# First unit's last tap on DVE, the second stage begun beside the end of the first, head biases loaded behind the seventh piece of expert weights

**Profile.** One profiled execution on the slowest core, in us unless ns is written; L12 is line 12 of the kernel. 1 busy time (PEld: TensorE's weight loads), 2 busy tenths in 40 slices (PEclk: granted clock), 3 DMA queues, 4 the chain that ended last, 5 costly groups with the idle time before them and its releaser, 6 DMA issues. The chain is left out here.

```text
span 747.7 us, 13583 instructions
## 1 busy us (share of the span) xinstructions
PE 649.0 (87%) x4278; PEld 554.3 (74%) x4278; DVE 483.9 (65%) x1245; ACT 397.5 (53%) x1084; POOL 246.9 (33%) x445
## 2 busy tenths in 40 slices
PE   0898768977888888699999999999999999999554
PEld 0676558966777776588899998889888988988332
DVE  6599534666777775123327425386788669989996
ACT  2554226645788788334435223634583368467654
POOL 3377733435777775514440001000200011111211
PEclk9999979997999999899999999999999999999855
DMA  8500012210100100030000000000000000000001
GB/s 322 198 1 0 1 33 40 39 28 8 21 15 14 20 13 8 10 111 0 1 1 1 1 1 1 0 1 1 1 1 0 1 9 15 1 2 1 22 0 43
DMA packets 30501, 18.50 MB, mean 25 GB/s; under 512 B 23854, under 2 KB 28526, under 8 KB 30062
## 3 DMA queue, kind: packets, MB, share of 16 engines
q1 hardware_dynamic: 30446, 17.80, 8.2%
HBM read 16.22 MB, written 1.57 MB: 24 GB/s over the span
## 5 line engine op out<-in xcount | busy, mean ns | idle before, releaser
L564 PE MATMUL PS<-WD,G 128*128 128x192 f32 x960 | 164.4, 327 | 0.0
L564 PE MATMUL PS<-X,WU 128*128 128x512 f32 (+1 forms) x720 | 155.6, 368 | 4.1 <-DMA wg<-in_wg 2.7
L564 PEld LDWEIGHTS PS<-WD,G 128*128 128x128 f32 x960 | 155.8, 190 | 1.0
L1101 ACT ACTIVATE G<-PS,cols 128x512 f32<-128x512 f32 (+1 forms) x144 | 88.1, 616 | 124.3 <-PE PS L564 122.6
L564 PEld LDWEIGHTS PS<-X,WU 128*128 128x128 f32 x720 | 121.3, 190 | 28.6 <-ACT G L1101 3.7
L1072 ACT ACTIVATE E<-PS,nmC 128x128 f32<-128x128 f32 x192 | 67.3, 397 | 0.9 <-DVE nmC L1489 0.9
L2043 POOL TENSOR_TENSOR E<-E,rdC 128x512 f32<-128x512 f32 x48 | 48.6, 1039 | 30.1 <-DVE rdC L1495 30.1
L1281 DVE SCALAR_TENSOR_TENSOR cv<-x,cols,cv 128x512 f32<-128x512 f32 x80 | 45.6, 642 | 4.9 <-ACT cv L990 4.9
L1281 DVE SCALAR_TENSOR_TENSOR H<-PS,comb,H 128x192 f32<-128x192 f32 x64 | 24.0, 409 | 37.8 <-PE PS L564 37.7
L2128 POOL TENSOR_SCALAR rsF<-rsF 128x1 f32<-128x1 f32 x16 | 5.4, 339 | 128.6 <-ACT q2F L1226 128.6
L564 PE MATMUL PS<-cv,wpw 128*128 128x256 f32 x128 | 30.9, 397 | 19.4 <-POOL cv L1996 19.4
(11 more groups left out here) (261 smaller groups left out, 1374.3 us busy)
## 6 DMA issues: line engine op xcount, KB each, us to landing
raw<-in_w_ffn SPq DMA_DIRECT2D x32, 120.0 KB, 2.6
WD<-in_w_ffn SPq DMA_DIRECT2D x1, 2880.0 KB, 15.3
x<-in_x0b SPq DMA_DIRECT2D x1, 1572.0 KB, 8.0
rows<-in_rows SPq DMA_DIRECT2D x1, 1314.0 KB, 10.7
out<-H SPq DMA_DIRECT2D x3, 384.0 KB, 2.6
MIX<-in_w_in SPq DMA_DIRECT2D x1, 1024.0 KB, 5.6
x<-in_x1b SPq DMA_DIRECT2D x1, 786.0 KB, 9.7
x<-in_x0a SPq DMA_DIRECT2D x1, 524.0 KB, 3.3
```

What stands on the lines that cost most here:

```text
L564: return nc.tensor.matmul(o, l, r, start=start, stop=stop, **kw)
L1101: act.activation(q["G"][:, m, 0:size * T], up_bank(m)[:, 0:size * T], ACT.Gelu, bias=cols[:, HB + w * HCH + m:HB + w * HCH + m + 1]).then_ ...
```

**Starting point.**

- time, median of 3 runs: 752.67 us (752.63 to 753.51)
- the profiled execution: 750.02 us, span 747.7 us
- busy, share of the span: PE 87%, PEld 74%, DVE 65%, ACT 53%, POOL 33%
- stage A, stage B in the trace: 0 to 96 us, from 96 us on
- TensorE waiting for GpSimd's cv, once: 19.4 us
- TensorE waiting for DVE's znC, once: 4.8 us
- TensorE waiting for ScalarE's kTB, longest of 3: 4.7 us
- granted clock, 20 to 80, 97 to 110, 110 to 114, 114 to 150 us: 1.00, 0.69, 1.00, 0.95

**Computes.**

```python
# stage A: convolution over time, pointwise product, FFT, layer norm
h = jax.lax.conv_general_dilated(transpose(x), w_dw, padding='SAME', feature_group_count=192) + b_dw  # 7 taps
h = jax.nn.relu(jnp.einsum('od,bds->bos', w_pw[:, :, 0], h) + b_pw)
h = max_over_pairs_in_time(h)                      # 256 -> 128 steps
y = jnp.real(jnp.fft.fft2(h))
h = (y - mu) * jax.lax.rsqrt(var + EPS) * gamma + beta
# stage B: h + attention(layernorm(h)), one head of width 192
...
# stage C: attention of 12 heads of width 16, weights in_w, biases in_b (the head biases)
# stage D: feed-forward block and four experts on their gates (the expert weights)
# stages E, F: a recurrent (wkv) block and a quantised gated block
```

**Modification.** In stage A the first unit's last tap is added by DVE in place of GpSimd, right behind DVE's taps; DVE's first tap waits for one of ScalarE's two tiles instead of both; `cols` is loaded first. The statistics, the power and the normalisation of stage B's first row move one to two steps forward. DVE and GpSimd count up their first phase semaphore inside the loop, after the last pooling and the last tap, and no longer at its end; three small tile groups that they still use then are placed where stage B writes nothing; the wait for stage B's zeroed tiles moves from ahead of the stage to its first scores. The six loads of the head biases go from behind the second piece to behind the seventh.

```diff
@@ -307,6 +307,9 @@
                 ("st", [128, 6]), ("mv", [128, 2]), ("rs", [128, n_rs]), ("zn", [128, 256]))}
 
 
+        st = [sb(f"stA{i}", [128, 6]) for i in range(4)]
+        mv = [sb(f"mvA{i}", [128, 2]) for i in range(4)]
+        rs = [sb(f"rsA{i}", [128, 2]) for i in range(4)]
         Bm = dict(wqk=sb("wqk", [128, 2, 384]), wv=sb("wv", [128, 2, C]), **normed_rows("B", 2))
         mem = ExitStack()
         scope.append(mem)
@@ -319,9 +322,6 @@
         hp = [sb(f"hp{i}", [128, 2, T]) for i in range(4)]
         hT = [sb(f"hT{i}", [128, 2, T]) for i in range(4)]
         Z = [sb(f"Z{i}", [128, 2 * C]) for i in range(2)]
-        st = [sb(f"stA{i}", [128, 6]) for i in range(4)]
-        mv = [sb(f"mvA{i}", [128, 2]) for i in range(4)]
-        rs = [sb(f"rsA{i}", [128, 2]) for i in range(4)]
         A = dict(lt0=lt0, lt1=lt1, x0=x0, x1=x1, wpw=wpw, fd=fd, fs=fs, cv0=cv0, cv1=cv1, hp=hp, hT=hT, Z=Z, yn=yn, st=st, mv=mv, rs=rs)
         scope.pop().close()
 
@@ -466,9 +466,10 @@
 
             eng.wait_ge(s[f"in_w{u.slot}"], u.v // 2 * 16 + 16 if isinstance(u.v, int) else (u.v - u.slot) * 8 + 16)
 
-        def phase_end(eng, name, k):
-
-            eng.drain().then_inc(s["phase_" + name], 1)
+        def phase_end(eng, name, k, marked=False):
+
+            if not marked:
+                eng.drain().then_inc(s["phase_" + name], 1)
             for n in ("pe", "act", "dve", "pool"):
                 eng.wait_ge(s["phase_" + n], k)
 
@@ -477,9 +478,9 @@
         def _(sp):
             def load(dst, name, sem):
                 sp.dma_start(dst, d[name]).then_inc(s[sem], 16)
+            load(cols[:, :], "cols", "in_x0")
             load(A["x0"][:, 0:2], "x0a", "in_x0")
             load(A["x1"][:, 0:2], "x1a", "in_x0")
-            load(cols[:, :], "cols", "in_x0")
             sp.dma_start(A["wpw"][:, 0, 0:C], d["wpw"][:, 0, :]).then_inc(s["in_pw"], 16)
             for p in range(2):
                 r = slice(64 * p, 64 * p + 64)
@@ -516,6 +517,8 @@
                 for g in range(3):
                     sp.dma_start(Cm["wo"][64 * (g % 2):64 * (g % 2) + 64, g // 2, :],
                                  d["woC"].rearrange("(j x) g n -> g j x n", x=32)[g, :, 0:HD, :]).then_inc(s["in_C"], 16)
+            def head_biases():
+
                 sp.wait_ge(s["qk_packed"], 3)
                 for first, at in ((QB, (0, 64, 128)), (KB, (256, 320, 192))):
                     bias = d["cols"].rearrange("(j x) n -> n j x", x=32)[first:first + 3, :, 0:HD]
@@ -530,7 +533,7 @@
                 after(sp, "w_lo", u, back=2)
                 sp.dma_start(raw[u.slot][:, :, :], w_ffn[:, :, bass.ts(u.v, PIECE)]).then_inc(s[f"in_w{u.slot}"], 16)
 
-            pipelined(sp, B, 2, 2, [(load_piece, 0), (only(1, head_weights), 0)])
+            pipelined(sp, B, 2, 8, [(load_piece, 0), (only(1, head_weights), 0), (only(6, head_biases), 0)])
             ended(2)
             pipelined(sp, B, 2, 2, [(lambda u: load_piece(shifted(u)), 0)])
             ended(3)
@@ -639,6 +642,8 @@
                 q, k = m_["qT"][u.slot], m_["kT"][u.slot]
                 after(pe, "b_qk", u)
                 after(pe, "b_exp", u, back=1)
+                if u.lo == 0:
+                    pe.wait_ge(s["padded"], 15)
                 mm(PS[:, 3, 0:T], q[:, 0, :], k[:, 0, :], True, False)
                 mm(PS[:, 3, 0:T], q[:, 1, :], k[:, 1, :], False, True).then_inc(s["b_scored"], 1)
 
@@ -655,7 +660,6 @@
                     .then_inc(s["b_attended"], 1)
 
             pe.wait_ge(s["in_B"], 80)
-            pe.wait_ge(s["padded"], 15)
             c = Cm
 
             def c_turn(u):
@@ -986,7 +990,7 @@
             def a_tap(u):
                 after(act, "pointwise", u, back=2, per=2)
                 act.activation(a["cv0"][u.slot][:, :, :], a["x0"][:, u.v, :, 0:S], ACT.Identity,
-                               bias=col("b_dw", 0), scale=cols[:, TAP:TAP + 1])
+                               bias=col("b_dw", 0), scale=cols[:, TAP:TAP + 1]).then_inc(s["tap0"], 1)
                 act.activation(a["cv1"][u.slot][:, :], a["x1"][:, u.v, 0:S], ACT.Identity,
                                bias=col("b_dw", 1), scale=cols[:, TAP + TAPS:TAP + TAPS + 1]).then_inc(s["tap0"], 1)
 
@@ -1300,16 +1304,25 @@
             def a_taps(u):
                 if u.lo == 2:
                     dve.wait_ge(s["in_x"], 32)
-                after(dve, "tap0", u)
                 for k in range(1, TAPS - 1):
-                    if k > 1:
+                    if k == 1:
+                        after(dve, "tap0", u, per=2, k=1)
+                    else:
                         after(dve, "tap_a", u, per=TAPS - 2, k=k - 1)
                     stt(a["cv0"][u.slot][:, :, :], a["x0"][:, u.v, :, k:k + S], cols[:, TAP + k:TAP + k + 1],
                         a["cv0"][u.slot][:, :, :], ALU.mult, ALU.add).then_inc(s["tap_a"], 1)
-                    if k > 1:
+                    if k == 1:
+                        after(dve, "tap0", u, per=2)
+                    else:
                         after(dve, "tap_b", u, per=TAPS - 2, k=k - 1)
                     stt(a["cv1"][u.slot][:, :], a["x1"][:, u.v, k:k + S], cols[:, TAP + TAPS + k:TAP + TAPS + k + 1],
                         a["cv1"][u.slot][:, :], ALU.mult, ALU.add).then_inc(s["tap_b"], 1)
+                if u.lo == 0:
+                    after(dve, "last_product", u)
+                    after(dve, "tap_a", u, per=TAPS - 2)
+                    tt(a["cv0"][0][:, :, :], a["cv0"][0][:, :, :], a["lt0"][:, :, :], ALU.add).then_inc(s["last_tap"], 1)
+                    after(dve, "tap_b", u, per=TAPS - 2)
+                    tt(a["cv1"][0][:, :], a["cv1"][0][:, :], a["lt1"][:, :], ALU.add).then_inc(s["last_tap"], 1)
 
             def a_pool(u):
                 for p in range(2):
@@ -1360,13 +1373,18 @@
 
             def b_first(u):
 
+                if u.v == B // 2 - 4:
+                    b_stats(Unit(0, 0, 0))
                 if u.v == B // 2 - 2:
-                    b_stats(Unit(0, 0, 0))
+                    b_norm(Unit(0, 0, 0))
+
+            def a_mark(u):
+
                 if u.v == B // 2 - 1:
-                    b_norm(Unit(0, 0, 0))
-
-            pipelined(dve, B // 2, 2, 2, [(a_stats, 4), (b_first, 4), (a_taps, 1), (a_norm, 4), (a_pool, 2)])
-            phase_end(dve, "dve", 1)
+                    dve.drain().then_inc(s["phase_dve"], 1)
+
+            pipelined(dve, B // 2, 2, 2, [(a_stats, 4), (b_first, 4), (a_taps, 1), (a_norm, 4), (a_pool, 2), (a_mark, 2)])
+            phase_end(dve, "dve", 1, marked=True)
 
 
             m_ = Bm
@@ -1988,6 +2006,8 @@
                     .then_inc(s["b_rstd"], 1)
 
             def a_last_tap(u):
+                if u.lo == 0:
+                    return
                 cv0, cv1 = a["cv0"][u.slot][:, :, :], a["cv1"][u.slot][:, :]
                 after(pool, "last_product", u)
                 after(pool, "tap_a", u, per=TAPS - 2)
@@ -1996,11 +2016,16 @@
                 pool.tensor_tensor(cv1, cv1, a["lt1"][:, :], ALU.add).then_inc(s["last_tap"], 1)
 
             def b_first(u):
-                if u.v == B // 2 - 2:
+                if u.v == B // 2 - 3:
                     b_rstd(Unit(0, 0, 0))
 
-            pipelined(pool, B // 2, 2, 2, [(a_rstd, 4), (a_last_tap, 1), (a_affine, 4), (b_first, 4)])
-            phase_end(pool, "pool", 1)
+            def a_mark(u):
+
+                if u.v == B // 2 - 1:
+                    pool.drain().then_inc(s["phase_pool"], 1)
+
+            pipelined(pool, B // 2, 2, 2, [(a_rstd, 4), (a_last_tap, 1), (a_mark, 1), (a_affine, 4), (b_first, 4)])
+            phase_end(pool, "pool", 1, marked=True)
             m_ = Bm
 
             def pack_heads():
```

**Effect.** Faster: a run takes 2.3% less time than it did.

The kernel after takes 736.25 us (735.11 to 736.99, four runs) against 753.09 us (752.63 to 755.60, four runs) of the kernel before: a ratio of 0.9768, interval 0.9742 to 0.9795, or 16.8 us less. The profiled execution took 736.77 us, its span is 734.8 us.

A forecast was written before the change was run, and what follows sets the result against it. TensorE's three waits bound the kernel, and from the last on every stage follows the one before; removing 6.5 + 4.5 + 5.7 = 16.7 us of 752.67 gives 736 us, 8 times in 10 within 732 to 742.

The forecast's parts named there:

- The start: First unit's last tap to DVE: TensorE starts near 12.7, not 19.38, 6.7 us earlier; some 6.5 us stay.
- The seam: First to second stage: zTB copy at about 91, not 96.19; second unit still waits for DVE and GpSimd; 4.5 us.
- The head biases: Six loads moved behind the seventh piece: TensorE's wait for the third piece goes, 4.7 us, plus 1 us of clock.
- The larger loss: First stage: DVE's extra 1.1 us mostly absorbed by its idle time, so of 6.7 us some 6.5 stay.
- 1 us of clock: After TensorE's wait for the third piece: it restarts slower; without the wait 1 us is gained.
- The sum: Whole kernel: 6.5 + 4.5 + 5.7 = 16.7 us off 752.67, giving 736 us.
- The way to the other side: Strongest case against a gain: three losses of 5, 7 and 6 us, ending near 754 us; slower given 0.02.
- the biases would stall the eighth piece: Second stage's weight loads: the moved bias loads delay the eighth piece instead, by 5 us.
- the transform's matrices would not have landed: First stage's start: the earlier start is eaten by waiting for loads of the transform's matrices, 7 us.
- the seam would leave the clock low: Between first and second stage: TensorE stays at its lower clock for another 6 us.

The follow-up runs named there:

- the same 23 runs of before: The kernel before, unchanged, run 23 more times beside the follow-up experiments: median 752.29 us, between 749.49 and 755.47 us.

**Why the prediction was right.**

The main cause of the 16.8 us: TensorE, on which everything behind depends, lost three waits in the first 120 us, and each was worth about what the trace before shows for it. Together they put stage C's first products 16.48 us earlier (166.93 to 150.45). Each part alone, put into the kernel before, made it 4.5 (the start), 5.9 (the seam) and 5.5 us (the head biases) faster in the medians, 15.9 in sum. The whole change against the same 23 runs of before is 16.0, so within intervals of about 2 us on each part they add up.

- **The start, forecast 6.5 us, measured 6.06 at the end of the first stage.** TensorE began at 12.88 us instead of 19.38. The cause is not that DVE adds faster (its two additions took 1.02 us, GpSimd's two take 1.34 + 0.72 when undisturbed) but that GpSimd's first addition ran beside DVE's unbroken row of taps and was held up by them: it took 6.63 us and ended at 18.55, 1.1 us after DVE's taps at 17.43. With DVE merely made to wait for it, in the kernel before, the same addition took 1.34 us, and TensorE began at 13.89 us. The Trainium skill ("SBUF — State Buffer", section "SBUF: two separate sides") calls the port pair that DVE and GpSimd share "an exclusive lock, not a bandwidth split", held for one instruction, also by DVE operations with two SBUF inputs, as these taps are, against a GpSimd operation that reads SBUF, as this addition does. The trace agrees that the addition was kept out, 6.63 against 1.34 us; here it was held over some ten DVE instructions in a row. The forecast didn't name this cause; it took the 6.63 us from the row. One step was off: the taps on DVE were to begin 0.6 us sooner and began 0.34 sooner (6.41 against 6.75), as ScalarE's own first operation came at 5.48 instead of 5.33, waiting for the last x tile, which is now issued behind `cols`. With the start alone changed they began 0.37 us later than before (7.12). The larger loss, 0.44 us between the first product and the end of the stage, had been put at 0.2. With the start alone changed, the end of the first stage came 5.0 and 5.2 us earlier than in two profiles that had the old start and the same low clock, and the median fell by 4.5 us (3.1 to 6.4), so 6.5 was too much for this part by that measure.
- **The seam, forecast 4.5 us, measured 4.5 after the change (10.55 - 6.06 at the third row) and 4.65 alone.** ScalarE's copy came 5.7 us earlier against TensorE's last product, but the second row needs DVE and GpSimd to be through with the first stage, so 4.20 us of waiting came back as one for znB, the second row's input. The forecast counted on just that limit.
- **The head biases, forecast 4.7 us of wait and 1 us of clock, measured 5.97 (from 10.55 to 16.52) and 6.0 alone.** TensorE's wait of 4.69 us went, and the products behind it, 2.70 us for twelve at the lower clock, take 1.50. The forecast had the six loads, behind the packing, in front of the third piece of expert weights. In the profile before that piece was held by two things: 4.8 us in which the queue stood until GpSimd had packed the weights, and the loads' own 3.93 us. The move took both away, and how the gain splits between them was not measured. Behind the seventh piece the six loads, 4.00 us on the queue, made nobody wait. What the lead gained above the wait, 1.3 us (5.97 - 4.69), the forecast had put at 1 us of clock; 1.20 of it are the twelve products.
- **The sum, forecast 16.7 us, measured 16.48 at the third stage and 16.8 in the medians (736.25 us against 736).** The misses of 0.4 us less and 0.3 us more nearly cancel. That the time came within 0.3 us of the forecast is in part luck. The kernel after lost 3.1 us of its lead between the third and fourth stage, where TensorE's granted clock was 0.50 for some 16 us and 0.67 to 1.00 before; the forecast doesn't have it. The medians hide it because the profiled execution before was 3.07 us below the median of its runs. Fastest against fastest the gain is 14.4 us.
- **The way to the other side.** It had been that the biases would stall the eighth piece, that the transform's matrices would not have landed, and that the seam would leave the clock low. None of this cost the time it was given: TensorE had no wait above 0.5 us from 92 to 149 us, where the biases and the eighth piece are loaded, the transform's products at 20.85 us waited only for ScalarE's hT (2.14 us, as in the kernel before at 27.12), and the first row's products at the seam ran at 1.58 us instead of 2.90. The lower clock did come back behind the wait for znB (granted clock 0.50 from 90 to 95 us), but the second row's twelve products took 2.77 us there and 2.66 before, so it cost nothing new.

What stays open: the medians of the parts alone carry intervals of about 2 us each way, so a loss or gain of 1 us between them can't be told. Whether the 3 us lost between the third and fourth stage are chance or come with the change is not shown, nor how much of the biases' gain is the queue's wait for the packing.

**What to carry to other kernels.**

Before an operation on GpSimd is called slow, look what DVE does beside it, and compare the same form elsewhere in the trace; a short wait or a place on DVE can be worth more than a faster instruction. At a seam between stages, ask which engine's last work really has to be done before the next stage's first, and mark there; then look for the second unit's chain, since that is where the wait returns. Loads that are needed a stage later belong behind the prefetched ones that are needed now, in a place where the queue has slack. A wait on the queue holds every load behind it (4.8 us here), so look at the queue's own waits too.

**What the runs showed of the hardware.**

- A GpSimd addition of 128x512 float32 took 6.63 us beside DVE's back-to-back `scalar_tensor_tensor` taps, in the profile before and in the two that had the seam alone or the biases alone changed, and 1.26 to 1.39 us where DVE was idle or through with its taps. DVE didn't slow down beside it: 0.53 us per tap operation either way (20 in 10.68 us, 10 in 5.38 us).
- Later in the first stage both sides lose. GpSimd's additions of 128x192 took 1.04 and 1.11 us where DVE's next taps began beside them, and 0.58 where DVE read PSUM, and ten taps took 6.02 us there instead of 5.35. Timeline of before:

```profile
35.36 5.35 DVE L1281 SCALAR_TENSOR_TENSOR cv<-x,cols,cv 128x512 f32<-128x512 f32 x10
...
42.49 0.58 POOL L1977 TENSOR_TENSOR yn<-yn,rows 128x192 f32<-128x192 f32 x1
...
43.64 6.02 DVE L1281 SCALAR_TENSOR_TENSOR cv<-x,cols,cv 128x512 f32<-128x512 f32 x10
43.70 1.11 POOL L1977 TENSOR_TENSOR yn<-yn,rows 128x192 f32<-128x192 f32 x1
```

- What the clock does differs between executions by nearly as much as a part of this change is worth. The eight products of the first transform took 2.82 us in two profiled executions and 4.51 us in four, with the code before ahead of them in two of the four; between stages C and D three of six profiled executions spent 3 us more than the others on the same code. A single pair of profiles can be 4 us off the medians; the leads at single events show where.
